# Sums of squares as dense products with transposes behind them, directions by pairs of tiles, and a new order of the instruction streams

## The diff under test

The ones become a wide, mostly zero matrix from which each job takes a shifted window, so that the sums of squares of a half are accumulated in one bank as (heads x 512 tokens): the ones are now the weights, and the squares move, 512 columns at a time. ScalarE takes the root of that whole, and four transposes (`turn_norms`) bring it to tokens by heads. `directions` of the first half takes two jobs by two tiles in one call and waits for each job's rotation alone. The orders of the three streams are new, and the second half of the projection weights is loaded before the first FFN unit. Cut from the diff: buffer names, semaphores and the declaration of the views.

```diff
@@ -74,7 +74,8 @@
 
 C_IDENT = 0
 C_ONES4 = C_IDENT + P
-C_SIGN = C_ONES4 + 4
+ONES_AT = FIRST_HEADS - 4
+C_SIGN = C_ONES4 + 2 * FIRST_HEADS - 4
 C_BIAS = C_SIGN + 1
 C_END = C_BIAS + QK_JOBS
 
...
@@ -317,9 +321,9 @@
                 ge(sp, w32_ready, u - 1)
                 sp.dma_start(two(SCL, u, UC), scales_d[u]).then_inc(scales_loaded[u % 2], 16)
 
-            load_unit(0)
             for k in range(KT):
                 load_weights(1, k)
+            load_unit(0)
             sp.dma_start(bv, bv_d.partition_broadcast(P)).then_inc(biases_loaded, 16)
             sp.dma_start(bo, bo_d.partition_broadcast(P)).then_inc(biases_loaded, 16)
             sp.dma_start(rows, x_rows.rearrange("t p n -> p t n")).then_inc(rows_loaded, 16)
...
@@ -373,10 +377,8 @@
 
             def root(half):
                 act.wait_ge(norm_summed, half + 1)
-                heads = head_slice(half)
-                nc.scalar.activation(norms[:, :, heads],
-                                     norm_bank[:, 0:TT * NORM_HEADS].rearrange("p (t n) -> p t n", t=TT)[:, :, heads],
-                                     ACT.Sqrt).then_inc(norm_ready, 1)
+                count = heads_of(half)
+                nc.scalar.activation(roots[0:count, :], norm_bank[0:count, :], ACT.Sqrt).then_inc(norm_ready, 1)
 
             def sine(u):
                 act.wait_ge(dif_ready, u + 1)
...
@@ -504,9 +506,11 @@
 
             def norm_inverse(half):
 
-                dve.wait_ge(norm_ready, half + 1)
-                r = norms[:, :, head_slice(half)]
-                own.done(nc.vector.tensor_scalar(r, r, NORM_EPS * W_SCALE, TWO_PI, ALU.max, ALU.mult))
+                dve.wait_ge(norm_turned, half + 1)
+                r = norms[half]
+                own.done(nc.vector.tensor_scalar(
+                    r, norm_bank[:, 0:TT * heads_of(half)].rearrange("p (t n) -> p t n", t=TT),
+                    NORM_EPS * W_SCALE, TWO_PI, ALU.max, ALU.mult))
                 nc.vector.reciprocal(r, r).then_inc(norm_used, 1)
 
             def normalise(n):
...
@@ -517,13 +521,12 @@
                 bank_ = feat[half][n % 2]
                 count = tiles.stop - tiles.start
                 dve.wait_ge(norm_used, half + 1)
-                dve.wait_ge(feat_ready, 2 * n + 2 if half == 0 else 2 * TT)
+                dve.wait_ge(feat_ready, n + 1)
                 mine = ANG[:, 0:512] if half == 0 else bank_
-                heads = head_slice(half)
                 own.done(nc.vector.tensor_tensor(
                     mine.rearrange("p (t h e) -> p t h e", t=count, e=E),
                     bank_.rearrange("p (t h e) -> p t h e", t=count, e=E),
-                    norms[:, tiles, heads].unsqueeze(3).to_broadcast([P, count, heads.stop - heads.start, E]), ALU.mult))
+                    norms[half][:, tiles, :].unsqueeze(3).to_broadcast([P, count, heads_of(half), E]), ALU.mult))
                 own.done(nc.vector.tensor_scalar(turns, mine, ROUND, None, ALU.add))
                 if half == 0:
                     by_tile = [v.rearrange("p (t n) -> p t n", t=count) for v in (turns, mine, bank_)]
...
@@ -766,29 +769,44 @@
 
             def sum_squares(half):
 
+                if half == 1:
+                    pe.wait_ge(norm_used, 1)
                 for s in JOBS_OF[half]:
                     pe.wait_ge(squared, s + 1)
-                    for tt in range(TT):
-                        at = tt * NORM_HEADS + 4 * s
-                        last = nc.tensor.matmul(norm_bank[:, at:at + 4], squares[:, s, tt * P:(tt + 1) * P],
-                                                cst[:, C_ONES4:C_ONES4 + 4], start=True, stop=True)
+                    at = C_ONES4 + ONES_AT - 4 * (s - JOBS_OF[half].start)
+                    last = nc.tensor.matmul(norm_bank[0:heads_of(half), :], cst[:, at:at + heads_of(half)],
+                                            squares[:, s, :], start=s == JOBS_OF[half].start,
+                                            stop=s == JOBS_OF[half].stop - 1)
                 last.then_inc(norm_summed, 1)
 
+            def turn_norms(half):
+
+                pe.wait_ge(norm_ready, half + 1)
+                count = heads_of(half)
+                for tt in range(TT):
+                    last = nc.tensor.transpose(norm_bank[:, tt * count:(tt + 1) * count],
+                                               roots[0:count, tt * P:(tt + 1) * P], ident[0:count, 0:count])
+                last.then_inc(norm_turned, 1)
+
             def directions(n):
 
-                half, tt = divmod(n, TT)
-                if tt == 0:
+                half, part = divmod(n, 4)
+                tiles = range(2 * (part // 2), 2 * (part // 2) + 2) if half == 0 else range(TT)
+                jobs = JOBS_OF[0][2 * (part % 2):2 * (part % 2) + 2] if half == 0 else JOBS_OF[1]
+                if n == 0:
                     pe.wait_ge(prepared, 2)
-                    pe.wait_ge(rotated, JOBS_OF[half].stop)
                 width = 4 * E * len(JOBS_OF[half])
                 per_bank = 512 // width
-                for s in JOBS_OF[half]:
-                    at = (tt % per_bank) * width + (s - JOBS_OF[half].start) * 4 * E
-                    for c in range(2):
-                        last = nc.tensor.matmul(feat[half][tt // per_bank][:, at:at + 4 * E],
-                                                ring32[s][:, c * TB + tt * P:c * TB + (tt + 1) * P],
-                                                rdir[:, c * 4 * E:(c + 1) * 4 * E], start=c == 0, stop=c == 1)
-                last.then_inc(feat_ready, 1)
+                for s in jobs:
+                    pe.wait_ge(rotated, s + 1)
+                    for tt in tiles:
+                        at = (tt % per_bank) * width + (s - JOBS_OF[half].start) * 4 * E
+                        for c in range(2):
+                            last = nc.tensor.matmul(feat[half][tt // per_bank][:, at:at + 4 * E],
+                                                    ring32[s][:, c * TB + tt * P:c * TB + (tt + 1) * P],
+                                                    rdir[:, c * 4 * E:(c + 1) * 4 * E], start=c == 0, stop=c == 1)
+                if half == 1 or part % 2:
+                    last.then_inc(feat_ready, 1)
 
             def sum_heads(rt):
 
...
@@ -879,36 +897,35 @@
 POOL_ORDER = [("rows_bias", 0), ("rows_bias", 1), ("rows_bias", 2), ("rows_bias", 3), ("product", 0), ("product", 4),
               ("product", 1), ("product", 5), ("product", 8), ("product", 12), ("product", 9), ("product", 13)]
 
-SCALAR_ORDER = ([("prepared", 0), ("narrow", 0), ("whi", 0), ("square", 0), ("square", 1), ("square", 2), ("square", 3)] +
-                [("root", 0)] + [("weights_high", k) for k in range(KT)] +
-                [("sine", 0), ("sine", 1), ("rescore", 0), ("sine", 2), ("rescore", 1), ("sine", 3),
-                 ("square", 4), ("square", 5), ("narrow", 1), ("root", 1), ("whi", 1), ("narrow", 2), ("sine", 4),
-                 ("turned", 0), ("sine", 5),
-                 ("rescore", 4), ("sine", 6), ("rescore", 5), ("sine", 7), ("turned", 1),
-                 ("keep_high", 0), ("keep_high", 1), ("whi", 2), ("narrow", 3),
-                 ("whi", 3), ("narrow", 4), ("turned", 2), ("whi", 4), ("narrow", 5), ("turned", 3)])
+SCALAR_ORDER = ([("prepared", 0)] + [("weights_high", k) for k in range(KT)] +
+                [("square", 0), ("square", 1), ("square", 2), ("square", 3), ("narrow", 0), ("root", 0), ("whi", 0),
+                 ("sine", 0), ("sine", 1), ("sine", 2), ("rescore", 0), ("sine", 3), ("rescore", 1),
+                 ("square", 4), ("square", 5), ("narrow", 1), ("root", 1), ("sine", 4),
+                 ("sine", 5), ("rescore", 4), ("turned", 0), ("sine", 6), ("rescore", 5), ("sine", 7),
+                 ("turned", 1), ("whi", 1), ("narrow", 2),
+                 ("keep_high", 0), ("keep_high", 1), ("whi", 2), ("narrow", 3), ("turned", 2),
+                 ("whi", 3), ("narrow", 4), ("turned", 3), ("whi", 4), ("narrow", 5)])
 SCALAR_EARLY = {1: [("whi", 5)]}
 SCALAR_BETWEEN = {2: [("keep_high", 2), ("keep_high", 3)]}
 
-VECTOR_ORDER = ([("weights_low_0", k) for k in range(KT)] + [("prepare", 0), ("dq", 0), ("wlo", 0)] +
-                [("rotate", k) for k in range(4)] + [("weights_low_1", k) for k in range(KT)] +
-                [("norm_inverse", 0), ("norm", 0), ("dif", 0), ("dif", 1), ("norm", 1), ("dif", 2), ("value", 0), ("scores", 0),
-                 ("dif", 3), ("scores", 1), ("value", 1), ("scores", 2), ("product", 2), ("product", 6), ("scores", 3),
-                 ("rotate", 4), ("rotate", 5), ("product", 3), ("product", 7), ("norm_inverse", 1),
-                 ("norm", 2), ("dif", 4), ("dif", 5), ("dif", 6), ("dif", 7), ("dq", 1), ("scores", 4), ("scores", 5),
-                 ("wlo", 1), ("scores", 6),
-                 ("product", 10), ("product", 14), ("scores", 7), ("product", 11), ("product", 15),
```

(36 more changed lines are left out.)

## The computation

```python
q, k, v = (x @ W.T + b for W, b in ...)      # 16 query heads, 8 key/value heads, D = 32
q, k = rotary(q), rotary(k)
def feats(x):                                # R: 16 x 32
    n = sqrt(sum(x * x, -1))
    p = (x / max(n, 1e-6)) @ R.T
    return concat([sin(p), cos(p)], -1) / sqrt(32)
kv  = einsum('bhsf,bhsd->bsfd', feats(k), v) # a sum over the heads of one token
out = einsum('bhsf,bsfd->bhsd', feats(q), kv).reshape(b, s, 512) @ Wo.T + bo
x = layernorm(x + out)
gate, up = x @ Wg.T, x @ Wu.T                # weights decoded from 4-bit codes and scales
x = layernorm(x + (gelu_tanh(gate) * up) @ Wd.T)
```

## Baseline

| | |
|---|---|
| time, median of 3 runs | 394.1 us (390.71 to 406.01) |
| the profiled execution's own time | 390.56 us |
| its span, slowest core | 388.8 us (387.4 to 388.8 over the cores) |
| busy: PE, DVE, ACT, POOL | 357.1, 323.5, 172.2, 26.7 us |
| granted clock of TensorE, mean over the execution, slowest core | 0.943 of full speed |
| chain that ended last, by engine | PE 62%, DVE 22%, issue 6%, ACT 5%, DMA 3% |
| attention and first layer norms, up to the steady FFN | 0 to about 128 us of the span |
| FFN from there | 128.2 to 388.8 us: PE busy 242.21, DVE 232.03 of 260.60 us |

### Profiler output for the unedited kernel

The page is one execution under the profiler, slowest core; times in us unless marked ns, Lnnn a source line. Parts: engine busy times, 40 slices in busy tenths (PEclk is TensorE's granted clock), DMA queues, the critical chain, the costliest instruction groups (busy, mean ns, idle before and its releaser), DMA issues.

```text
span 388.8 us, 5338 instructions; the slowest of 8 cores (387.4 to 388.8 us)
## 1 busy us (share of the span) xinstructions
PE 357.1 (92%) x1922; PEld 212.3 (55%) x1922; DVE 323.5 (83%) x668; ACT 172.2 (44%) x270; POOL 26.7 (7%) x20
## 2 busy tenths in 40 slices
PE   5989979979989799999999999999999999887980
PEld 1479849947957575444444444444444444554740
DVE  1379795669887798999999999999999999985377
ACT  3352570390343456445454654455546544543220
POOL 2214070053000000000000000000000000000000
PEclk9975795999999999999999999999999999996996
DMA  7992000100140033324334242233332432300002
GB/s 189 253 304 66 0 30 0 39 18 2 54 118 19 2 117 101 101 88 110 108 109 110 71 134 85 91 110 108 109 109 61 137 85 98 109 29 0 2 0 109
DMA packets 17546, 32.85 MB, mean 85 GB/s; under 512 B 1904, under 2 KB 2288, under 8 KB 17392
## 3 DMA queue, kind: packets, MB, share of 16 engines
q1 hardware_dynamic: 17520, 32.52, 27.7%
HBM read 31.46 MB, written 1.05 MB: 84 GB/s over the span
## 4 chain that ended last, share of the span: by engine, by line
PE 62%; DVE 22%; issue 6%; ACT 5%; DMA 3%; SPq 2%; DVEq 0%; ACTq 0%
PE bank L832 36%; PE bank L842 17%; PE bank L788 5%; DVE weights L674 3%; DMA code_ring<-codes 3%; PE bank L773 2%; DVE zone_d L550 1%; DVE zone_a L685 1%; DVE misc L594 1%; ACT weights L422 1%; DVE fp_bits L667 1%; DVE zone_c L716 1%; DVE bank L561 1%; PE bank L762 1%; DVE misc L561 1%
## 5 line engine op out<-in xcount | busy, mean ns | idle before, releaser
L832 PE MATMUL bank<-x_transposed,zone_a 128*128 128x512 f16 (+1 forms) x384 | 67.5, 335 | 5.4 <-DVE zone_c L720 5.2
L832 PE MATMUL bank<-x_transposed,weights 128*128 128x256 f16 (+1 forms) x384 | 64.8, 326 | 2.1 <-issue 1.8
L441 ACT ACTIVATE zone_d<-zone_c 128x512 f16<-128x512 f32 (+1 forms) x40 | 21.8, 545 | 84.0 <-DVE zone_c L720 84.0
L674 DVE SCALAR_TENSOR_TENSOR weights<-fp_bits,scale_ring 128x1024 f32<-128x1024 fp8e5 x48 | 58.4, 1216 | 0.2
L832 PEld LDWEIGHTS bank<-x_transposed,zone_a 128*128 128x128 f16 x384 | 38.5, 101 | 33.8 <-DVE zone_a L685 4.3
L832 PEld LDWEIGHTS bank<-x_transposed,weights 128*128 128x128 f16 x384 | 37.4, 98 | 29.6 <-issue 4.2
L832 PE MATMUL bank<-x_transposed,zone_b 128*128 128x512 f16 x192 | 42.7, 379 | 0.0
L422 ACT ACTIVATE weights<-weights 128x1024 f16<-128x1024 f32 x18 | 19.0, 1054 | 36.3 <-DVE weights L674 36.3
L842 PE MATMUL bank<-zone_a,zone_d 128*128 128x512 f16 x144 | 33.9, 382 | 0.8 <-DVE zone_d L691 0.8
L709 DVE SCALAR_TENSOR_TENSOR zone_c<-zone_c,bank 128x512 f32<-128x512 f32 (+1 forms) x40 | 23.0, 576 | 13.3 <-ACT zone_c L428 13.2
L842 PE MATMUL bank<-weights,zone_d 128*128 128x512 f16 x144 | 33.7, 379 | 0.0
(11 more groups left out here) (85 smaller groups left out, 476.0 us busy)
## 6 DMA issues: line engine op xcount, KB each, us to landing
code_ring<-codes SPq DMA_DIRECT2D x48, 256.0 KB, 3.0
scale_ring<-scales SPq DMA_DIRECT2D x48, 256.0 KB, 2.7
zone_a<-wqkv SPq DMA_DIRECT2D x8, 256.0 KB, 9.8
zone_a<-xblk SPq DMA_DIRECT2D x4, 256.0 KB, 7.0
rows<-x_rows SPq DMA_DIRECT2D x1, 1024.0 KB, 14.8
wo_rows<-wo SPq DMA_DIRECT2D x1, 1024.0 KB, 17.3
out<-rows SPq DMA_DIRECT2D x4, 256.0 KB, 2.2
rotary_table<-table SPq DMA_DIRECT2D x1, 512.0 KB, 10.1
```

The lines of the kernel that those rows point to most:

```text
L441: nc.scalar.activation(inter[:, nt, 0, lo:hi], inter32[:, t % 2, lo:hi], ACT.Copy).then_inc(inter_hi, 1)
L674: nc.vector.scalar_tensor_tensor(by_nibble(two(W32, u, UW)), by_nibble(two(BITS, u, UW).bitcast(F8)), FP4_BITS * FFN_SCALE, two(SCL, u, UC ...
L832: last = nc.tensor.matmul(ps[:, lo:hi], hidden_weight(c, m, kt, a, nt), xt[:, h, kt, lo:hi], start=(kt == 0 and a + h == 0), stop=(kt == K ...
```

## Measured

Faster: a run takes 3.5% less time than it did.

The changed kernel takes 0.9649 of the time before (95% interval 0.958 to 0.9719), 3.5% less; its undisturbed executions took 377.35 and 378.35 us, those of the kernel before 390.56, 390.71 and 390.84 us, and the ratio counts a further one of 394.1 us. In many executions, the profiled one of the changed kernel among them, some cores of a die run at a lower clock whatever the kernel; the comparisons leave these out, the medians of all runs (394.89 against 400.06 us) do not, and rows are taken from undisturbed cores, here core 2.

The account below looks back on a forecast made before the run. TensorE was taken to set the pace first in the attention stage; gains of 2 to 3, 1 to 2 and 2.5 to 3 us sum to 5.5 to 8 us, taking 390.56 to about 384 us; predicted 384.5 us, 379 to 392.

Parts of the forecast that it names:

- The FFN keeps its work and the gain passes through it.: FFN behind the attention stage: its 260.60 us of the span keep their work, and the gain ahead is carried in unchanged.
- The first half's sums cost 3.6 us instead of 5.9 us if the clock holds.: First half's sums of squares on TensorE: dense 512-column products cost about 3.6 us at clock 1.00, against 5.9 us.
- The half clock returns under the directions, so the first half is ready 2 to 3 us earlier.: First half's directions on TensorE: same number, half clock expected again under them; first half ready 2 to 3 us earlier.
- The second half wins 1 to 2 us, from work moved into VectorE's wait.: Second half: products and a reduction fill VectorE's 4.58 us wait, less of the 2.53 us gap; together 1 to 2 us.
- The tail wins 2.5 to 3 us, limited by TensorE's wait between the output projections.: Second half's sines onward: VectorE's 5.10 us and TensorE's 2.56 us waits go, TensorE's being what counts; 2.5 to 3 us.
- The way to a slower kernel: Attention stage: half-clock dense products, TensorE behind roots and transposes, first layer norm delayed; about 6 us, 397 us; slower: chance 0.05.
- The sum of 5.5 to 8 us: Whole attention stage: gains of first half, second half and tail together, taking 390.56 us to about 384 us.

## Afterwards

### Why the prediction was right in direction and half the size

I predicted 384.5 us, 379 to 392 us, with a chance of 0.42 for faster by over 2% and 0.53 for within 2%. The undisturbed executions, 377.35 and 378.35 us, lie 1 to 2 us below that range: the direction was right, the size about half.

The main cause: in the attention stage VectorE no longer stands waiting. From 15 us to the scaling of the second half's directions it is busy for 37.09 us before (slowest core) and 37.08 us after (core 2, whose rows stand for the changed kernel), but idle for 13.35 us before and 3.41 us after; this is the whole of the 9.95 us by which that scaling comes earlier (65.44 to 55.49 us). Of the old idle time 7.6 us were waits for TensorE, nearly all for the directions, which are gone on core 2, and most of the rest waits for weight conversions on ScalarE. Behind the scaling, up to the first attention add, the idle time falls from 6.64 to 1.96 us, because no weight conversion stands before the sines. So the attention stage ends 15.3 us earlier (third attention add at 99.71 us on core 2, 114.98 us on the slowest core before; 15.0 us in the mean of the eight cores), and nearly all of the gain is there. The time fell by 13 us only, since it is that of the slowest core, and the spans of the changed kernel spread more (370.1 to 376.6 us over the cores of its undisturbed executions).

No single part of the change carries it. With the old directions alone (tile by tile, behind the rotations of all jobs) the kernel lost 3 to 4 us (381.24 us); with the old 4-column sums and the first half's old order (first FFN unit ahead of squares and rotations) together 4 to 5 us (382.63 us); with the second half's rotations back behind a product and a score sum about 2 us (379.51 us, an interval that overlaps that of the changed kernel); and with the weight unit put back before the sines 3.8 us in the mean span of undisturbed cores. The old sums alone cost 2 to 3 us (380.45 us, one execution), the first half's old order alone nothing (376.88 and 377.88 us).

Point by point:

- *The FFN keeps its work and the gain passes through it.* Right: from the rounding of unit 3 to the end 281.80 us, before 283.00 us.
- *The first half's sums cost 3.6 us instead of 5.9 us if the clock holds.* Right: 3.61 us, at clock 1.00. But the dense form is not what shortens them: with the old 4-column sums put back they took 3.63 to 3.74 us on the five cores where the clock was still 1.00. What the dense form does is keep the clock up for the directions, where these follow without a long wait.
- *The half clock returns under the directions, so the first half is ready 2 to 3 us earlier.* This is the step that failed. The clock stayed at 1.00 on all eight cores, the directions took 7.57 us instead of 13.88 us, and the first scaling began 6.45 us earlier (35.60 to 29.15 us). The step took the half clock for a property of 64-column products. The runs show that it depends on what goes before: with the 4-column sums the directions took 12.0 to 13.9 us, with dense sums alone in the old kernel, and a wait of 2.44 us behind them, three quarters of the directions took 10.50 us; with dense sums and no wait 5.57 us. With the 4-column sums put back, the three cores where the clock had fallen ahead of the directions began the first scaling at 31.9 to 32.7 us, about as early as the step had it, and ended at 377.3 to 378.7 us. Being ready earlier is not a gain by itself, though: with the first half's old order the first scaling began at 31.1 to 35.5 us on seven cores, and the kernel lost nothing, since VectorE then had less to do behind it. And under the second half's directions the half clock did return: on cores 3 and 5 they took 7.09 us at 0.50, as long as before (7.06 us), and these cores have the longest spans of the undisturbed ones, 373.5 and 374.1 us.
- *The second half wins 1 to 2 us, from work moved into VectorE's wait.* Mis-sized: 9.95 - 6.45 = 3.5 us. VectorE's wait of 4.58 us for the second directions is gone altogether. I missed that the rotations moved ahead of a product and a score sum; undone, that cost about 2 us.
- *The tail wins 2.5 to 3 us, limited by TensorE's wait between the output projections.* Mis-sized, and by the wrong wait: from the second scaling to the third add it takes 44.2 us instead of 49.5 us. VectorE comes to the first add without a wait in both kernels, so what counted was its own idle time ahead of that, 6.64 us and then 1.96 us. With about 2 us of weight work moved behind, the first add came 16.7 us earlier, of which 1.4 us were given back by the third add. TensorE's wait went too; it is busy there for 36.50 of 36.50 us.
- *The way to a slower kernel (dense sums at half clock, transposes that hold TensorE, the weight unit in the way of the layer norm).* None of it came: the transposes took 0.42 us with 2.00 us of directions in front, while ScalarE took the root; only in the second half did TensorE wait 1.03 us for it.

The sum of 5.5 to 8 us was thus half of the 13 us measured, too low at the clock and at the tail alike. That the separate losses come near the whole gain when added is no proof that they add: the sums and the early directions act through the same clock, and the first half's order cost nothing alone.

### What to carry to other kernels

Price a stretch of small products on TensorE at both levels of the clock, and ask what the engine does just before: dense sums with the directions right behind them shortened the directions by 6 us, while the dense form alone in the old kernel, with a wait of 2.44 us behind it, made that only 1 to 2 us faster. Look first at the engine whose busy time stays the same while the stage gets shorter (here VectorE, 37.09 and 37.08 us): the waits that it loses are the gain, and a faster product on another engine counts only as far as it ends such a wait. Where a helper engine works in order, look at what stands before the instruction that others wait for; when it is moved, the next blocker in that stream can take its place, so read the whole stream (with the weight unit alone moved away in the old kernel, a copy on ScalarE waited 3.58 us between two sines, and 2.7 us were won). And when the metric is the slowest of eight cores, read all eight spans: a clock that fell early on three cores alone cost the kernel 2 to 3 us.

### What the runs showed of the hardware

- TensorE was busy 5.92 of 6.00 us with 4-column f32 products, and yet the granted clock went from 1.00 to 0.50, the lower of its two levels (1.2 GHz), within the stretch of the sums in the kernel before; 16-column weights with 512 columns moving kept 1.00. The Trainium skill ("TensorE: Matmul & The Clock Gate", the section on HAM oscillation) puts the loss down to idle gaps of the engine; this trace shows a fall (1.00 at 22 to 23 us, 0.50 from 24 us on, core 7) after an idle time of only 0.88 us, and the measurement decides.
- With the directions held back until all rotations were done, cores of one execution differed: where TensorE had stood still for 0.9 to 1.1 us behind the dense sums, the later 48 instructions of the directions took 5.57 us (three cores), where it had stood still for 1.5 to 2.0 us, 9.7 to 10.5 us (five cores).
- The same 64-column f32 products took 2.00 us for 16 instructions at 1.00 (changed kernel) and 7.06 us for 32 at 0.50 (kernel before).
